# Starting a running sum from its first two tiles instead of from a copy of the first

### What does this kernel compute?

```python
xq = xq * scale[None, None, None, :]
xk = jnp.repeat(xk, rep, axis=2)
xv = jnp.repeat(xv, rep, axis=2)
scores = jnp.einsum('bqhd,bkhd->bhqk', xq, xk)
probs = jax.nn.softmax(scores.astype(jnp.float32), axis=-1).astype(xq.dtype)
out = jnp.einsum('bhqk,bkhd->bqhd', probs, xv)
out = out.reshape(B, S, H * D)
return out @ o_w.T + o_b
```

### What was edited?

VectorE's stage `begin`, which copied the first probs tile of a unit to running_sum, is gone, together with its entry in the plan and its signal. The add at `kt == 1` now takes the first probs tile as its first operand, where the others take running_sum. It waits for the last add of the unit before in the copy's place. GpSimd's adds are left as they are.

```diff
-    "begin": {"prob_sum0": 1}, "add": {"prob_sum0": 1, "prob_sum1": 1},
+    "add": {"prob_sum0": 1, "prob_sum1": 1},
...
-            plan.put("add" if kt else "begin", *((u, kt) if kt else (u,)))
+            if kt:
+                plan.put("add", u, kt)
...
-            def begin(u):
-                dve.wait_ge(*after("exp", "scores", u, 0))
-                dve.wait_ge(*after("prob_sum0", "add", u - 1, KT - 1))
-                vector.tensor_copy(running_sum[:, :], prob_slot(u, 0, 0)).then_inc(S["prob_sum0"])
-
             def add(u, kt):
                 probabilities = prob_slot(u, kt, 0)
                 dve.wait_ge(*after("exp", "scores", u, kt))
+                so_far = running_sum[:, :] if kt > 1 else prob_slot(u, 0, 0)
                 total = running_sum[:, :] if kt < KT - 1 else prob_sum[0][:, :]
                 if kt == 1:
-                    dve.wait_ge(*after("prob_sum0", "begin", u))
+                    dve.wait_ge(*after("prob_sum0", "add", u - 1, KT - 1))
                 else:
                     dve.wait_ge(*after("prob_sum0", "add", u, kt - 1))
                 if kt == KT - 1:
                     dve.wait_ge(*after("sums", "sums", u - 1))
-                vector.tensor_tensor(total, running_sum[:, :], probabilities, ALU.add).then_inc(S["prob_sum0"])
+                vector.tensor_tensor(total, so_far, probabilities, ALU.add).then_inc(S["prob_sum0"])
```

More of the change, by code:

```diff
@@ L1723, in _ @@
                 "split_q": split_q, "split_v": split_v, "softplus": softplus, "scale_q": scale_q, "v_split": v_split,
-                "q_split": q_split, "max_s": max_s, "begin": begin, "add": add, "bq2": bq2_, "mask": mask,
+                "q_split": q_split, "max_s": max_s, "add": add, "bq2": bq2_, "mask": mask,
                 "v2_block": v2_block_, "sigs_a": sigs_a, "sigs_b": sigs_b, "x1": x1, "stats": stats,
```

### What did one profiled run look like?

How to read it: one execution, slowest core, us unless ns; L and a number is a source line. 1 busy time by engine, 2 the same in 40 slices (tenths; PEclk the granted TensorE clock), 3 DMA queues, 4 the chain that set the end, 5 groups by cost and what they waited for, 6 DMA issues and landing times. The chain is left out here.

```text
span 1991.5 us, 27483 instructions
## 1 busy us (share of the span) xinstructions
PE 1814.0 (91%) x9300; PEld 880.5 (44%) x9300; DVE 1149.7 (58%) x2685; ACT 1166.4 (59%) x1571; POOL 993.7 (50%) x1010
## 2 busy tenths in 40 slices
PE   3999999999999989999999989989999999999962
PEld 2644454454644345354544435445464444444441
DVE  5365546556376655747457564756547556566454
ACT  3357756667466655666566655666746665657532
POOL 3334546455545544545644544554654455446623
PEclk7799999999999999999999989999999999999985
DMA  4100000000200000010200000000010000000000
GB/s 155 43 4 9 1 12 1 15 19 12 54 11 1 1 22 1 1 33 1 64 1 12 1 1 22 1 23 10 22 33 1 1 1 22 1 1 1 22 0 11
DMA packets 41309, 32.29 MB, mean 16 GB/s; under 512 B 21008, under 2 KB 35408, under 8 KB 41168
## 3 DMA queue, kind: packets, MB, share of 16 engines
q1 hardware_dynamic: 41168, 30.53, 5.8%
HBM read 13.48 MB, written 4.19 MB: 9 GB/s over the span
## 5 line engine op out<-in xcount | busy, mean ns | idle before, releaser
L1238 ACT ACTIVATE probs<-key_scores 128x1024 f32<-128x1024 f32 x512 | 524.1, 1024 | 520.9 <-PE key_scores L970 407.6
L990 PE MATMUL attended<-probs,v_all 128*64 128x512 f32 x2048 | 563.4, 623 | 0.1
L1804 POOL TENSOR_TENSOR prob_sum<-prob_sum,probs 128x512 f32<-128x512 f32 x384 | 493.4, 1285 | 132.7 <-ACT probs L1238 102.4
L1482 DVE CUSTOM_DVE_ANT_0 relu<-max_scores,relu 128x512 f32<-128x512 f32 x512 | 332.9, 688 | 379.8 <-PE max_scores L948 376.9
L970 PE MATMUL key_scores<-q_high,k_chain 64*128 64x512 f32 x2048 | 463.9, 449 | 32.5 <-ACT probs L1238 31.0
L970 PEld LDWEIGHTS key_scores<-q_high,k_chain 64*128 64x128 f32 x2048 | 194.4, 186 | 478.9 <-issue 242.8
L1229 ACT ACTIVATE relu<-max_scores 128x1024 f32<-128x1024 f32 x256 | 261.3, 1021 | 37.9 <-PE max_scores L948 37.7
L1502 DVE TENSOR_TENSOR running_sum<-running_sum,probs 128x512 f32<-128x512 f32 x384 | 266.3, 694 | 15.3 <-ACT probs L1238 6.6
L948 PE MATMUL max_scores<-k_max,q_high 64*128 64x512 f32 x1024 | 217.6, 421 | 47.7 <-DVE row_max L1482 41.1
L1800 POOL TENSOR_TENSOR prob_sum<-probs 128x512 f32<-128x512 f32 x64 | 82.1, 1283 | 261.4 <-PE misc L1000 252.3
L970 PE MATMUL key_scores<-q_low,k_chain 64*128 64x512 f32 x1024 | 205.2, 397 | 0.0
(11 more groups left out here) (422 smaller groups left out, 2074.4 us busy)
## 6 DMA issues: line engine op xcount, KB each, us to landing
k_chain<-k_chain SPq DMA_DIRECT2D x32, 256.0 KB, 3.7
buf_a<-in_x SPq DMA_DIRECT2D x8, 512.0 KB, 4.4
k_max<-k_max SPq DMA_DIRECT2D x16, 256.0 KB, 3.7
x_in<-in_x SPq DMA_DIRECT2D x7, 512.0 KB, 4.2
out_x<-buf_b SPq DMA_DIRECT2D x7, 512.0 KB, 2.9
shift_row<-row_max SPq DMA_DIRECT2D x128, 2.0 KB, 2.0
heads_out<-in_qkv_wT SPq DMA_DIRECT2D x1, 1536.0 KB, 8.2
wo<-in_o_wT SPq DMA_DIRECT2D x1, 1024.0 KB, 5.6
```

The lines of the kernel that those rows point to most:

```text
L990: tensor.matmul(attended[head * HD:(head + 1) * HD, :], v_all[:, kt, g * HD:(g + 1) * HD], prob_slot(u, kt, head), start=kt == 0, stop=kt ...
L1238: scalar.activation(probs[(u * KT + kt) % len(probs)][:, :, :], key_scores[:, :, :], ACT.Exp).then_inc(S["exp"])
L1482: vector.tensor_tensor_reduce(out=relu[:, head, :], in0=max_scores[:, head, :], in1=relu[:, head, :], scale=1.0, scalar=-3.4e38, op0=ALU.a ...
L1804: gpsimd.tensor_tensor(prob_sum[1][:, :], prob_sum[1][:, :], probabilities, ALU.add).then_inc(S["prob_sum1"])
```

### What were the times without the change?

| | |
|---|---|
| time, median of 3 runs (lowest to highest) | 1993.29 us (1989.26 to 1996.21) |
| profiled execution, its time / its span | 1993.29 us / 1991.5 us |
| TensorE matmul busy | 1814.0 us, 91% |
| ScalarE (ACT) busy | 1166.4 us, 59% |
| VectorE (DVE) busy | 1149.7 us, 58% |
| GpSimd (POOL) busy | 993.7 us, 50% |
| granted TensorE clock, mean | 0.96 of full speed |

### What was expected?

The prediction took TensorE, passing work to ScalarE's exponential and back, to bound the kernel. It summed 1993.3 - 4.5 - 1 + 1.5 and gave 1989.5 us, with a range of 1980 to 1998 us.

### Faster or slower?

Slower: a run takes 0.64% more time than it did.

The kernel became slower: 2007.5 us in the median of 4 runs (2006.72 to 2008.36) against 1992.89 us before. The ratio is 1.0064, with a 95% interval of 1.0043 to 1.0086. The profiled execution has a span of 2005.0 us against 1991.5 us, so 13.5 us more, at a mean granted TensorE clock of 0.957 against 0.960.

What follows compares the result with a forecast made beforehand.

Steps and rivals of the forecast that it cites:

- the removed copy: 64 VectorE copies gone, 43.9 us of work: about 4.5 us back at TensorE's row_max waits, 1 us at ScalarE's.
- the new operands: 64 VectorE adds reading two SBUF tiles: 0.4 us extra each, up to 25 us of VectorE, put at 1.5 us.
- TensorE sets the pace: TensorE, busy 91% of the span, trades work with ScalarE's exponential between key_scores tiles; VectorE counts only when late.
- a quarter of these waits: Of TensorE's 26 row_max waits, a quarter come behind a copy: 6 or 7 times 0.69 us, about 4.5 us.
- GpSimd stands idle when VectorE's add comes: GpSimd's first add waits for the previous unit's sums in 45 of 64 units, so the operands should cost less.
- A median of 1.082 us: Time of 512-column adds with both operands in SBUF, 0.681 us at the shortest; basis for the operands' extra cost.
- 25 us more on VectorE: Upper limit for 64 adds at 0.4 us extra; at the same share of the path, 2 or 3 us.
- The rival on the slower side: New adds regularly meet GpSimd and take 1.465 us; GpSimd's adds release probs buffers late: 2002 us; chance of slower 0.12.

### Why was the prediction wrong?

The measured cause: VectorE's first add of a unit, now with both operands in SBUF, begins while GpSimd's first add of the same unit runs, in 53 of 64 units, and is held up until that one is done. Its median rose from 0.69 to 1.65 us. ScalarE's exponential of `kt` 3, which overwrites the buffer that this add reads, then waits for it, and TensorE for the exponential. With that add made to read two SBUF tiles and nothing else changed, the kernel took 2005.19 us against 1992.17 us, ratio 1.0067 (1.0045 to 1.0090). The change as a whole gave 1.0064 (1.0043 to 1.0086).

The prediction took 5.5 us off for the removed copy and put 1.5 us on for the new operands. (Its terms add up to 1989.3 us, not to the 1989.5 us that it gives.) Measured apart, the removal gave nothing and the operands cost 13.0 us.

- **That TensorE sets the pace, and VectorE matters only where it is late.** This held. VectorE's busy time is 1149.7 us before and 1153.4 us after, and the kernel still lost 14.6 us.

- **That the copy's removal gives back about 4.5 us at TensorE's waits for row_max, and 1 us at ScalarE's waits.** It gave nothing. With the copy removed and the add that follows replaced by a copy of the second tile, which leaves the first tile out of the sum, the kernel took 1992.27 us against 1992.17 us (ratio 0.9998, 0.9987 to 1.0009), though VectorE had 44 us less to do. TensorE's waits for row_max fell only from 41.1 us in 26 waits to 38.3 us in 21. That a quarter of these waits stood behind a copy was a guess that no row bore out. The copy ran one step ahead of the add, in time that VectorE seems to have had to spare: in the kernel before it sat idle for 376.9 us in all until TensorE's max_scores came.

- **That the new operands cost 0.4 us for each add, and less in most units, since GpSimd stands idle when VectorE's add comes.** This is the step that failed. The extra was 0.74 us in the mean (1435 against 693 ns), and 0.96 us in the median. GpSimd's first add does wait for the sums of the unit before, in 45 of 64 units, but that wait ends just ahead of VectorE's add. The trace of the kernel before showed it: in one unit GpSimd's first add started at 299.31 us and VectorE's add at `kt` 1 at 299.49 us, and the distance was about 0.18 us in 47 of the 64 units. TensorE does the matmuls of max_scores, whose maxima VectorE takes just before this add, and right behind them those of the sums, which free GpSimd: in that unit they started at 297.73 and 298.05 us. The prediction read a wait of 252.3 us as a sign that GpSimd was idle at the right moment, and did not lay the two starts side by side. A median of 1.082 us, taken from another add of the same size that takes 0.681 to 1.465 us, could not stand for one that meets GpSimd at the same point in most units.

- **That 25 us more on VectorE costs 2 or 3 us, at the same share of the path as its other work.** This was too low too. The add grew by 47.5 us in all (91.9 us less 64 times 0.694 us), and the kernel lost 14.6 us, about three tenths of it. This add isn't an average one: ScalarE's fourth exponential of the unit waits for its end. Before, that exponential came 0.77 us after the add's end in the median, and where it is held by the add it comes 0.17 us after it, so there were only about 0.60 us to spare, and the add now ends 0.96 us later. ScalarE's idle time ahead of the exponentials rose from 520.9 to 532.1 us, 11.2 us of the 13.5 us by which the span grew. With the operands left alone and the copy only moved right ahead of this add, which makes its result 0.80 us later with no instruction stretched, the kernel took 2007.71 us, ratio 1.0066 (1.0045 to 1.0086), and ScalarE waited for VectorE's sums 42 times, with 52.1 us.

- **The rival on the slower side: that the adds regularly meet GpSimd and GpSimd's adds are held up too, 2002 us, with a chance of 0.12 for slower.** VectorE's half of this mechanism is what happened, though the time came out 5.5 us above it. With GpSimd's first add cut to 64 of its 512 columns, so that it took 0.36 us, VectorE's add took 0.71 us, and the kernel took 1990.32 us (ratio 0.998, 0.9965 to 0.9995) with the rest of the change in place. The other half, GpSimd's adds being held up and releasing buffers late, happened in part: the adds took 1318 ns in the mean against 1285, but ScalarE's waits for them didn't grow (17.3 us before, 16.0 us after), and with GpSimd left alone and only the copy late the loss was whole. In the kernel with the short GpSimd add GpSimd was still held up and there was no loss; that alone would prove little, as GpSimd had less to do.

The Trainium skill, "SBUF — State Buffer", section "Who interferes with whom", says that a VectorE instruction with two SBUF inputs contends with a GpSimd instruction that reads SBUF, and that the one that is second waits until the first is done, while with one SBUF input at most, outside the 2-port modes, there is no contention. The trace agrees at both ends: 0.69 us for the copies and adds with one SBUF operand beside a running GpSimd add, 1.65 us for the add with two. It agrees on the order too: where VectorE's add began first, it took 0.70 us and GpSimd's 1.70.

### What carries over to other kernels?

Before an operand of a VectorE instruction moves from PSUM to SBUF, look in the timeline for what GpSimd runs when that instruction starts. If both are set free by neighbouring instructions of a third engine, they can meet in most rounds (here 53 of 64), and the add takes most of the rest of GpSimd's instruction on top of its own time, here 0.96 us of 1.10. Ask of a removed or lengthened instruction which buffer its end releases, and how long after that end the next writer starts: 44 us less work in a place with slack was worth nothing, while making one add 0.80 us later in each of 64 units, against about 0.60 us to spare, cost 0.66%.

### What did the runs show of the hardware?

- A VectorE add of 128x512 f32 takes the same time with two SBUF operands (0.70 us in the median where GpSimd's instruction was short) as with one in PSUM (0.69 us). Where GpSimd's add of SBUF tiles had begun 0.18 us earlier, it took about 1.65 us, ending 0.56 us after GpSimd's. It also ended 0.56 us after GpSimd's where that one was short.
- It goes the other way too, and what decides is which began first: GpSimd's add that started while VectorE's was still going took 1.60 us instead of 1.28. In six units VectorE's add began 0.12 us ahead of GpSimd's; VectorE's took 0.70 us, GpSimd's 1.70.
- A VectorE copy of 128x512 f32 from SBUF to PSUM was not held up by GpSimd: in each of two kernels over 50 such copies began during a GpSimd add, and the longest took 0.70 us.
